# A routed mixture of experts computed on tokens sorted by expert, in place of every expert on every token

## The diff under test

`norm_transpose`, `router` and `experts` are replaced by one block. All weights of the mixture are split once, in 9 units, and stay in SBUF. A job is 128 rows: 16 shared jobs (a tile of tokens in order, which also gives its logits) and then 47 tile jobs for each half of four sequences, 94 in all, whatever the routing; a tile job's rows all go to one expert. For each half, VectorE computes the top four, each token's place in the list sorted by expert (every expert's rows padded to whole tiles) and the expert of each tile. GpSimd writes each token's row (265 floats) to its four places in DRAM, by 32 indirect DMAs a half. Each tile job loads 128 sorted rows, transposes them, multiplies them upwards with the rows stationary (6 matmuls of 352 columns), reads its expert's number into a register of TensorE, transposes the hidden rows, multiplies downwards (5 matmuls of 256 columns), and its result is weighted and added to DRAM by an indirect DMA with addition. Two sums in DRAM take turns, three result buffers exist, and each addition waits for the one two jobs earlier. Each half's sums are then loaded back, added, normalised and added to x. During the first sublayer, DMAs fill the DRAM areas with blank rows.

```diff
+PARTS = ((0, 4), (4, 8))
...
+        @block.sync
+        def _(sp):
+            clear_rows(sp, m, blank, sem("blank_in"), sem("rows_cleared"))
...
-def router(nc, m, e):
...
+def most_tiles(part):
+
+
+    return (TOPK * rows_of(part) + NE * (P - 1)) // P
+
+
...
+    BRANCH, X = 0, 1
+    WID = NE + TOPK
+    NP = max(z - a for a, z in PARTS) * 2
+    jobs = [("shared", t // 2, t) for t in range(NT)] + [None] * LY
+    first_tile = []
+    for q, part in enumerate(PARTS):
+        first_tile.append(len(jobs))
+        jobs += [("tile", q, j) for j in range(most_tiles(part))]
...
+            def load_tile(i, kind, q, j):
+                n = tile_number(i)
+                if j == 0:
+                    sp.wait_ge(scattered[q], 16 * TOPK * 2 * (PARTS[q][1] - PARTS[q][0]))
+                if n >= RING:
+                    sp.wait_ge(t_done, i - RING + 1)
+                    sp.wait_ge(weight_ready, n - RING + 1)
+                else:
+                    sp.wait_ge(table_ready, len(PARTS))
+                sp.dma_start(xin[:, n % RING, :], m.io["sorted"][q][j * P:(j + 1) * P, :]).then_inc(x_in[n % RING], 16)
+
...
+            def load_sums(q, b):
+                if b == PARTS[q][0]:
+                    if q + 1 < len(PARTS):
+                        sp.wait_ge(scattered[q + 1], 16 * TOPK * 2 * (PARTS[q + 1][1] - PARTS[q + 1][0]))
+                    last = tile_index(q, most_tiles(PARTS[q]) - 1)
+                    for i in (last - 1, last):
+                        row_out(sp, i)
+                if b >= SUMS:
+                    sp.wait_ge(res.x_final, res.final(b - SUMS))
+                rows = slice((b - PARTS[q][0]) * T, (b - PARTS[q][0] + 1) * T)
+                for k, dst in enumerate((m.branch[:, pair(b)], second[:, b % SUMS, :])):
+                    sp.dma_start(dst.rearrange("p (u d) -> p u d", u=2),
+                                 m.io["sums"][q][k][rows, :].rearrange("(u p) d -> p u d", p=P)).then_inc(sums_in[b % SUMS], 16)
...
+            def scatter(q, n):
+                t, k = divmod(n, TOPK)
+                pool.wait_ge(routed, q + 1)
+                row = (2 * PARTS[q][0] + t) * ROW
+                pool.indirect_dma_start(m.io["sorted"][q], bass.IndirectOffsetOnAxis(index_of[:, q, t, k:k + 1], 0),
+                                        m.rows[:, row:row + ROW], None).then_inc(scattered[q], 16)
+
+            def add_rows(i, q, j):
+                pool.wait_ge(y_out, i + 1)
+                row_out(pool, i - 2)
+                pool.indirect_dma_start(m.io["sums"][q][j % 2], bass.IndirectOffsetOnAxis(ids[:, tile_number(i) % 8:tile_number(i) % 8 + 1], 0),
+                                        y[:, i % ADDS, :], None, compute_op=ALU.add).then_inc(y_added[i % ADDS], 16)
...
+            for pos in POSITIONS:
+                if pos % 2 == 0 and LJOB + pos // 2 < NSEQ + LNORM:
+                    norm_step(LJOB + pos // 2)
+                if pos == NT - 2 * LSTAT:
+                    for n in range(TOPK * 2 * rows_of(PARTS[0]) // T):
+                        scatter(0, n)
+                if pos == first_tile[0]:
+                    for i in range(NT - ADDS, NT):
+                        row_out(pool, i)
+                for q in range(1, len(PARTS)):
+                    if 0 <= (n := pos - first_tile[q - 1]) < TOPK * 2 * rows_of(PARTS[q]) // T:
+                        scatter(q, n)
+                if (job := at(pos, LY)) and job[1] == "tile":
+                    add_rows(job[0], job[2], job[3])
+                for q, k in parts_tail(pos):
+                    tail_step(q, k)
+            for q, k in last_tail():
+                tail_step(q, k)
...
+            def unit_high(u):
+                act.wait_ge(w_in[u], 48)
+                act.copy(up_high_w[:, unit(u, UPW)], up_raw[:, unit(u, UPW)]).then_inc(up_high, 1)
+                act.copy(down_high_w[:, unit(u, D)], down_raw[:, unit(u, D)]).then_inc(up_high, 1)
+                wait(act, w_low, u)
+                n = D if u == 0 else 2 * D
+                act.copy(rounded[:, 0:n], rest_raw[:, unit(u, D)]).then_inc(rest_high, 1)
...
+                if job := at(pos, LT):
+                    i, r = job[0], job[0] % 2
+                    act.wait_ge(t_done, i + 1)
+                    wait(act, up_done, i - 1)
+                    act.copy(xt[:, r, 0, :], xt_ps[r][:, 0:D]).then_inc(x_high, 1)
+                if job := at(pos, LU):
+                    i, r = job[0], job[0] % 2
+                    act.wait_ge(up_done, i + 1)
+                    wait(act, hid_ready, i - 1)
+                    if job[1] == "shared":
+                        act.activation(gated[:, r, :], up_ps[r][:, 0:HE], ACT.Silu).then_inc(lifted, 1)
+                    else:
+                        act.copy(gated[:, r, :], up_ps[r][:, HE:2 * HE]).then_inc(lifted, 1)
+                if job := at(pos, LH):
+                    i, r = job[0], job[0] % 2
+                    act.wait_ge(turned_h, i + 1)
+                    wait(act, down_done, i - 1)
+                    act.copy(ht[:, r, 0, :], ht_ps[r][:, 0:2 * P]).then_inc(h_high, 1)
+                if (job := at(pos, LU)) and job[1] == "tile":
+                    i, r = job[0], job[0] % 2
+                    act.wait_ge(product_ready, i + 1)
+                    wait(act, turned_h, i - 1)
+                    act.activation(h[:, r, 0:HE], gated[:, r, :], ACT.Silu).then_inc(silu_ready, 1)
...
+            def unit_low(u):
+                dve.wait_ge(up_high, 2 * u + 1)
+                dve.tensor_tensor(up_low_w[:, unit(u, UPW)], up_raw[:, unit(u, UPW)], up_high_w[:, unit(u, UPW)].bitcast(F32), ALU.subtract)
+                dve.wait_ge(up_high, 2 * u + 2)
+                dve.tensor_tensor(down_low_w[:, unit(u, D)], down_raw[:, unit(u, D)], down_high_w[:, unit(u, D)].bitcast(F32), ALU.subtract)
+                dve.wait_ge(rest_high, u + 1)
+                n, half = D if u == 0 else 2 * D, P // 2
+                dve.tensor_tensor(rest[half:P, unit(u, D)], rest_raw[half:P, unit(u, D)], rounded[half:P, 0:n].bitcast(F32), ALU.subtract)
+                dve.tensor_copy(rest[0:half, unit(u, D)], rounded[0:half, 0:n].bitcast(F32)).then_inc(w_low, 1)
...
+            def route(q):
+                a, z = PARTS[q]
+                if q == 0:
...
+                for t in range(n):
+                    ins = dve.max(best[:, t, :], sc[:, t, 0:NE])
+                link(ins)
+                link(dve.memset(best[:, 0:n, TOPK:8], LOWEST))
+                for t in range(n):
+                    ins = dve.match_replace(f[:, t, :], best[:, t, :], sc[:, t, :], 3.0e38)
+                link(ins)
+                dve.tensor_tensor(mask_b[:, 0:n, :], f[:, :, 0:NE], sc[:, :, 0:NE], ALU.not_equal).then_inc(masked, 1)
+                link(dve.tensor_tensor(mask[:, 0:n, :], f[:, :, 0:NE], sc[:, :, 0:NE], ALU.not_equal))
...
+                if job := at(pos, LT):
+                    i, r = job[0], job[0] % 2
+                    dve.wait_ge(x_high, i + 1)
+                    dve.tensor_tensor(xt[:, r, 1, :], xt_ps[r][:, 0:D], xt[:, r, 0, :].bitcast(F32), ALU.subtract).then_inc(x_low, 1)
+                    if job[1] == "tile":
+                        n, j = tile_number(i), job[3]
+                        if n >= 8:
+                            row_out(dve, i - 8)
+                        row = xin[:, n % RING, :]
+                        dve.tensor_copy(ids[:, n % 8:n % 8 + 1], row[:, D:D + 1]).then_inc(tag_ready, 1)
+                        dve.scalar_tensor_tensor(out=pick[:, n % 2, :], in0=row[:, D + 1 + TOPK:ROW], scalar=count[:, SLOT + j:SLOT + j + 1],
+                                                 in1=row[:, D + 1:D + 1 + TOPK], op0=ALU.is_equal, op1=ALU.mult).then_inc(picked, 1)
+                if job := at(pos, LY):
+                    i, r = job[0], job[0] % ADDS
+                    dve.wait_ge(down_done, i + 1)
+                    if i >= ADDS:
+                        row_out(dve, i - ADDS)
+                    if job[1] == "shared":
+                        dve.tensor_copy(y[:, r, :], y_ps[:, 0:D]).then_inc(y_out, 1)
+                    else:
+                        n = tile_number(i)
+                        dve.wait_ge(weight_ready, n + 1)
+                        dve.tensor_scalar(y[:, r, :], y_ps[:, 0:D], weight[:, n % 8:n % 8 + 1], None, ALU.mult).then_inc(y_out, 1)
+                if (job := at(pos, LT)) and job[1] == "tile":
+                    n = tile_number(job[0])
+                    dve.wait_ge(picked, n + 1)
+                    dve.tensor_reduce(weight[:, n % 8:n % 8 + 1], pick[:, n % 2, :], AX.X, ALU.add).then_inc(weight_ready, 1)
+                if job := at(pos, LU):
+                    i, r = job[0], job[0] % 2
+                    dve.wait_ge(lifted, i + 1)
+                    if job[1] == "shared":
+                        wait(dve, turned_h, i - 1)
```

(216 more changed lines are left out.)

587 lines of the change are left out of this document (263 added, 324 removed).

## The computation

```python
def _L0_ffn_ref(x, gate_w, gate_b, w1_shared, w2_shared, w3_shared, w1_routed, w2_routed, w3_routed):
    TOP_K = 4                                    # of 16 experts, D = 256, hidden width 176
    scores = jax.nn.sigmoid(jnp.einsum('ed,btd->bte', gate_w, x)) + gate_b
    weights, indices = jax.lax.top_k(scores, TOP_K)
    weights = weights / weights.sum(-1, keepdims=True)
    shared_out = jax.nn.silu(x @ w1_shared) * (x @ w3_shared) @ w2_shared
    router_probs = (weights[..., None] * jax.nn.one_hot(indices, n_experts, dtype=x.dtype)).sum(-2)
    h3 = jax.nn.silu(jnp.einsum('btd,edc->btec', x, w1_routed) * jnp.einsum('btd,edc->btec', x, w3_routed))
    experts_out = jnp.einsum('btec,ecd->bted', h3, w2_routed)
    return shared_out + jnp.einsum('bted,bte->btd', experts_out, router_probs)
```

## The kernel as it stood

| | |
|---|---|
| time before, median of 3 (lowest to highest) | 1334.35 us (1328.03 to 1335.09) |
| the profiled execution | 1332.61 us, its span 1330.6 us |
| PE matmul busy | 1128.4 us (85% of the span), 7424 instructions |
| DVE (VectorE) busy | 981.1 us (74%), 2352 |
| ACT (ScalarE) busy | 757.8 us (57%), 1741 |
| POOL (GpSimd) busy | 420.8 us (32%), 437 |

### One profiled run, no edit

One profiled execution on the slowest core, in us unless ns is written; L12 is line 12 of the kernel. 1 busy time (PEld: TensorE's weight loads), 2 busy tenths in 40 slices (PEclk: granted clock), 3 DMA queues, 4 the chain that ended last, 5 costly groups with the idle time before them and its releaser, 6 DMA issues. The chain is left out here.

```text
span 1330.6 us, 24370 instructions
## 1 busy us (share of the span) xinstructions
PE 1128.4 (85%) x7424; PEld 968.2 (73%) x7424; DVE 981.1 (74%) x2352; ACT 757.8 (57%) x1741; POOL 420.8 (32%) x437
## 2 busy tenths in 40 slices
PE   3389999999999945999999999999696487775795
PEld 2289999999999834888888888888575344442684
DVE  4799999999999775766766776776546466663465
ACT  5357777777777663665565566566451145555453
POOL 5577777777777570000200100110110001112023
PEclk9789999999999956999999999999888568786897
DMA  5000000000000052200000000000045313210201
GB/s 213 1 1 1 0 0 0 0 0 0 0 0 0 1 175 64 83 0 1 1 0 0 0 0 0 0 0 0 2 168 174 100 51 83 71 45 1 76 16 48
DMA packets 29370, 45.79 MB, mean 34 GB/s; under 512 B 4885, under 2 KB 22824, under 8 KB 28840
## 3 DMA queue, kind: packets, MB, share of 16 engines
q1 hardware_dynamic: 29320, 45.18, 10.6%
HBM read 34.14 MB, written 10.75 MB: 34 GB/s over the span
## 5 line engine op out<-in xcount | busy, mean ns | idle before, releaser
L289 POOL TENSOR_TENSOR r_rstd<-r_ve,minus_half 128x2 f32<-128x2 f32 x24 | 17.4, 724 | 631.7 <-DVE r_ve L277 631.7
L394 PE MATMUL h_ps<-xt,up_w 128*128 (+1 forms) x384 | 166.6, 434 | 2.2 <-DVE up_w L1068 2.2
L732 POOL TENSOR_TENSOR probs<-probs,inv 128x256 f32<-128x256 f32 (+1 forms) x128 | 125.9, 1002 | 100.3 <-DVE inv L760 100.3
L395 PE MATMUL h_ps<-xt,up_w 128*128 (+1 forms) x384 | 150.5, 392 | 0.0
L396 PE MATMUL h_ps<-xt,up_w 128*128 (+1 forms) x384 | 150.3, 391 | 0.0
L811 DVE TENSOR_TENSOR qpart<-qb,trig 64x512 f32<-64x512 f32 x128 | 136.1, 1063 | 7.7 <-ACT qb L678 4.9
L1536 PE MATMUL ws_ps<-k_stack,q_stack 50*128 50x256 f32 x256 | 69.8, 400 | 57.6 <-DVE wtop L1628 25.4
L716 ACT ACTIVATE probs<-probs,neg 128x128 f32<-128x128 f32 (+1 forms) x256 | 114.0, 460 | 2.3 <-DVE neg L781 2.3
L394 PE MATMUL eo_ps<-down_w,h_parts 128*128 128x256 f32 x384 | 108.5, 283 | 1.1 <-DVE h_parts L1085 1.1
L1628 DVE TENSOR_REDUCE wtop<-ws_ps 128x2 f32<-128x512 f32 x128 | 82.6, 687 | 36.0 <-PE ws_ps L1536 35.9
L395 PE MATMUL eo_ps<-down_w,h_parts 128*128 128x256 f32 x384 | 108.7, 283 | 0.0
(11 more groups left out here) (210 smaller groups left out, 3770.9 us busy)
## 6 DMA issues: line engine op xcount, KB each, us to landing
experts_raw<-in_experts SPq DMA_DIRECT2D x12, 768.0 KB, 4.2
qk_scratch<-wqk SPq DMA_DIRECT2D x16, 512.0 KB, 4.0
q_stack<-qk_scratch SPq DMA_DIRECT2D x96, 64.0 KB
k_stack<-qk_scratch SPq DMA_DIRECT2D x96, 64.0 KB
codes<-in_codes SPq DMA_DIRECT2D x1, 2304.0 KB, 9.2
x_res<-in_x SPq DMA_DIRECT2D x4, 512.0 KB, 5.7
wd_raw<-in_wd SPq DMA_DIRECT2D x1, 2048.0 KB, 10.7
wp_raw<-in_wp SPq DMA_DIRECT2D x1, 2048.0 KB, 15.1
```

What stands on the lines that cost most here:

```text
L394: pe.matmul(out, sh, mh, start=start and k == 0, stop=False, skip_group_check=True)
L395: pe.matmul(out, sh, ml, start=False, stop=False, skip_group_check=True)
L732: ins = pool.tensor_tensor(probs[:, j % 4, :, cols], probs[:, j % 4, :, cols], inv[:, j % 4, t:4:2].rearrange("p (u o) -> p u o", o=1).to_ ...
```

## Forecast, written ahead of the run

TensorE bounded the old mixture; hand-overs would limit the new tile jobs. Tile jobs of 291 us plus 20, 95 and 25 us make 431 against 481, about 50 us less: 1285 us, range 1210 to 1390.

## On the chip

| | before | after |
|---|---|---|
| time, median (lowest to highest) | 1334.72 us (1328.03 to 1341.54, 4 runs) | 1287.7 us (1280.55 to 1288.9, 4 runs) |
| the profiled execution's span | 1330.6 us | 1286.0 us |
| PE matmul busy | 1128.4 us | 990.4 us |
| POOL busy | 420.8 us | 635.7 us |

A forecast was written before the change was run, and what follows sets the result against it.

The forecast's parts named there:

- 94 jobs of 3.1 us, 291 us: Mixture's routed tile jobs: expected 3.1 us a job, so 94 jobs make 291 us.
- No engine alone limits a job, the hand-overs do: Tile job: TensorE 2.3 to 2.7 us, VectorE about 2.1, ScalarE 1.5; hand-overs between engines limit it.
- the forecast 2.3 to 2.7: TensorE's time in a tile job: 1.56 us for 3392 columns plus four transposes of at most 0.28 us each.
- The register read on TensorE: Tile job: named with the hand-overs as what limits a job; no size of its own.
- An addition lands after 4 to 6 us: Tile results added to DRAM: two to three times a plain store's 2.1 us, so 2 to 3 us a job.
- The strongest way to a slower kernel: GpSimd's additions: 2 us or more each, landing after 8.4 us; about 1400 us. Slower by over 0.5%: 0.29.
- The start, 20 and 95 us: Ahead of tile jobs: 20 us to the first shared job, about 95 us until the 32 scatters have landed.
- The end, 25 us: Behind the tile jobs: the last half's sums, norms and residual, 25 us, none of it hidden.
- 481 us before: Old mixture stage: about 51 us of norms, logits and router, then 428 us for 96 steps of 4.46 us.

## Looking back

### Why the prediction was right

The prediction was 1285 us, and the median is 1287.7 us. It priced the mixture, from its first norm to the next sublayer, as a start of 115 us, 94 tile jobs of 3.1 us and an end of 25 us, 431 us in all, against 481 us before. The mechanism held. The closeness is in part luck: the start, the end and the mixture before were each put 10 to 14 us too short, which cancels in part in the difference, and the time of the tile jobs was right only as a sum. The main cause of the 47 us is what it named: the steps had been limited by TensorE, and the tile jobs need much less of it. The 96 steps took 430.8 us, and TensorE was busy for 426.0 us of them; the 94 tile jobs take 287.0 us, with TensorE busy for 241.0 us. (The steps held the shared experts too, 8 of the 96; they are now part of the start.) The rival cause, that weights are no longer split in every step, is worth little: the kernel before with its repeated splits taken out, and TensorE's work left as it was, took 1324.0 us, and its steps 424.3 us. That is what the splits cost where TensorE hid them. No run splits the weights again in every tile job; VectorE took 3.4 us for the splits of two experts, so an estimate is 1.7 us more a job on top of the 2.0 us that it works for one, 3.7 us in place of 2.77. By that estimate splitting once is a condition of the gain, though not its source.

Point by point:

- **94 jobs of 3.1 us, 291 us.** Measured 3.05 us each, 287.0 us, but not as the prediction had it. The plain period is 2.77 us (260 us for all), and most of the rest comes from other work beside the jobs, which the prediction did not name. Between 640 and 690 us 16 jobs took 3.14 us each, because for each of them GpSimd had to issue one job's addition to DRAM (1.57 us) and one scatter of the second half's rows (0.98 us), with 0.3 us before either; that cost 6 us. The first half's sums, norms and residual, which run between tile jobs of the second half, stretched eleven of them by 15 us in all. The rest is filling and draining.
- **No engine alone limits a job, the hand-overs do.** Right, and the runs say which. In the plain stretch TensorE is busy for 2.5 us a job, inside the forecast 2.3 to 2.7, VectorE for 2.0 and ScalarE for 1.3. VectorE took the new tile's part before it read the older result out of the only result bank, and TensorE's next down products waited for that. With the result read first, which is one block of code moved, the plain period fell to 2.45 us, the tile jobs took 270.8 us and the kernel 1263.05 us. Some of its jobs took 2.00 us, so TensorE's own work was not the limit there either.
- **The register read on TensorE** was counted among the causes of 3.1 us. With the expert fixed a job took 2.65 us and the kernel 1277.6 us: 0.12 us a job.
- **An addition lands after 4 to 6 us.** It lands after 3.8 us. As each waits for the one two jobs before, that is 1.9 us a job, under the 2.77 us. With the result read first and additions landing after 4.1 us, they are the likely limit of the 2.45 us; that is read from the timeline and was not tested. The strongest way to a slower kernel, 2 us of GpSimd and 8.4 us to land, did not come: 1.56 us and 3.8 us. The Trainium skill, "DMA: Bandwidth & Descriptors", section "Anatomy of one DMA — SWDGE (gpsimd) path", fits a DMA of this queue as 2.0 us and its bytes over 436e3, which for the 128 KB of one addition gives an estimate of 2.3 us. The trace has 1.5 us more, for an addition with indices, and decides.
- **The start, 20 and 95 us.** This term was mis-sized: 126.7 us in place of 115. The 20 us to the first shared job were right (18 us); the 95 us from there to the first tile job were 109. Before, the start was 54.2 us. The prediction made the landing of the first half's 32 scatters its end. With half of these scatters left out, the first tile job started at the same time (594.4 us against 594.1) and the kernel took 1288.1 us. What sets it, as the rows show it, is the chain of norms, shared jobs, two routings and weight splits in each engine's fixed order, with the scatters ending in the same few microseconds: VectorE is busy for 98.95 of 126.7 us, and between 540 and 570 us for more than 9.1 us of every 10. Without VectorE's 27 us of weight splits the first tile job came 10.6 us earlier and the kernel took 1270.1 us; the chain of the compute engines, now with ScalarE the busiest, and the scatters then ended in the same moment.
- **The end, 25 us.** This term was mis-sized too: 34.8 us, against 10.3 before. The last addition is issued at 883.7 us, the sums are loaded at 887.4, added at 890.9, and four sequences of norm and residual, two in flight, last until the next sublayer's first transpose at 915.9 us.
- **481 us before.** This was short as well: the stage starts at 467.4 us and ends only with the next sublayer's first transpose at 962.7, 495.3 us. So the new mixture was put 17 us too short (431 against 448.5) and the old one 14 us, and the difference, 50 us, came out near the measured 46.8.
- **Why not more.** Of 143.8 us won in the expert work, 72.5 us are given back ahead of it and 24.5 us behind it: the sort needs all of a half's logits before its first tile, and the sums are complete only after its last. The halves are what keeps this in bounds. With all eight sequences as one part, 15 tile jobs fewer and nothing between them, the kernel took 1312.0 us: the expert work lost 63.8 us, the start grew by 70.0 and the end by 20.2.

### What to carry to other kernels

Routing tokens in place of computing all experts pays by the time per tile job times their number, and then the serial parts, sorting ahead and gathering behind, must be priced as their own stretches: here they took back two thirds of the gain. In a software pipeline with one result bank, let the engine that empties the bank do that before it turns to new input, or the waits close into a loop that is longer than any engine's work. And before a queue of transfers is called the limit of a stretch, see what else ends in the same microseconds: taking away one of several paths of equal length gives almost nothing.

### What the runs showed of the hardware

A scatter of 128 rows by an indirect DMA keeps GpSimd for 0.96 us with 0.30 us before the next, an addition for 1.55 us. Scatters that ran beside VectorE's longest subtraction (1408 columns, both inputs in SBUF) took 1.65 to 2.34 us, as this one:

```profile
540.45 1.62 DVE L1236 TENSOR_TENSOR up_low_w<-up_raw,up_high_w 128x1408 fp32r<-128x1408 f32 x1 [0.58 <-ACT up_high_w L1155]
541.27 1.65 POOL L1113 DMA_INDIRECT sorted<-rows,scatter_rows  x1 [0.30 <-issue]
```

With these subtractions (and the other splits' on VectorE) taken out no scatter took more than 1.41 us. The Trainium skill, "SBUF — State Buffer", section "Who interferes with whom", says that a VectorE instruction with two inputs in SBUF contends with a GpSimd instruction that reads SBUF; the scatters, which read their rows' numbers there, agree with it (1.65 to 2.34 us beside such a subtraction, 0.96 us without).
